# Two results banks in attention over heads, and another order of the turns of a Fourier layer

## The edit

In attention, the results of `mix` go to two banks in turn (`OUT + b % 2`), `mix` waits for the copies of the sums of one sequence before and for the product of two before, VectorE does reciprocal and product one sequence later, and TensorE does the scores ahead of the weights. In the layer step, the turns go by pairs of images, and `v_at` places the transform along h so that an image pair uses only banks that are already turned.

```diff
@@ -283,7 +283,10 @@
 
         def v_at(half, g, img):
 
-            return 4 * half + 2 * g + img // 2, HALF_KY * CH * (img % 2)
+            return 4 * half + 2 * (img // 2) + g, HALF_KY * CH * (img % 2)
+
+        U_ORDER = ((0, 0), (0, 1), (1, 0), (1, 1), (0, 2), (0, 3), (1, 2), (1, 3))
+        U_READY = (3, 4, 7, 8)
 
         def keep_mix(copy, part, st):
             src = PS[:, 2 * part + st, 0:HALF_KY * HALF_KX * OCT].rearrange("p (y x b) -> p y x b", x=HALF_KX, b=OCT)
@@ -389,7 +392,7 @@
                 for half in range(2):
                     for img in range(TILE_IMG):
                         if half == 0:
-                            pe.wait_ge(u_kept, it * 8 + TILE_IMG + img + 1)
+                            pe.wait_ge(u_kept, it * 8 + U_READY[img])
                             pe.sem_inc(passed, 1)
                         for ri in range(2):
                             for g in range(TILES):
@@ -614,17 +617,16 @@
             def layer_step(it, n, layer, last):
                 take_vecs(n, layer + 1)
                 dve.tensor_copy(conv[:, :].unsqueeze(1), q("conv").rearrange("p (l n) -> p l n", n=P)[:, bass.ds(layer, 1), :]).then_inc(conv_ready, 1)
-                for group in range(GROUPS):
-                    for img in range(TILE_IMG):
-                        dve.wait_ge(u_mm, it * 8 + TILE_IMG * group + img + 1)
-                        frm = PS[:, 4 * group + img, :].rearrange("p (h c) -> p c h", h=32)
-                        dve.transpose(U[:, img, KEPT_CH * group:KEPT_CH * (group + 1), :], frm).then_inc(u_kept, 1)
+                for group, img in U_ORDER:
+                    dve.wait_ge(u_mm, it * 8 + TILE_IMG * group + img + 1)
+                    frm = PS[:, 4 * group + img, :].rearrange("p (h c) -> p c h", h=32)
+                    dve.transpose(U[:, img, KEPT_CH * group:KEPT_CH * (group + 1), :], frm).then_inc(u_kept, 1)
                 for half in range(2):
                     for pair in range(TILE_IMG // 2):
                         dve.wait_ge(v_mm, it * 4 + 2 * half + pair + 1)
                         bank, _ = v_at(half, 0, 2 * pair)
                         for g in range(TILES):
-                            frm = PS[:, bank + 2 * g, 0:2 * HALF_KY * CH].rearrange("p (b c k) -> p b k c", b=2, c=CH)
+                            frm = PS[:, bank + g, 0:2 * HALF_KY * CH].rearrange("p (b c k) -> p b k c", b=2, c=CH)
                             kept = dve.transpose(MB[:, HALF_KY * half:HALF_KY * (half + 1), TILE_IMG * g + 2 * pair:TILE_IMG * g + 2 * pair + 2, :].rearrange("p k b x -> p b k x"), frm)
                         kept.then_inc(v_kept, 1)
 
@@ -1464,7 +1466,7 @@
         v_in = [sem(f"v_in_{n}") for n in range(GROUPS)]
         block = ctx.enter_context(nc.Block())
         of_tile = lambda A: A.rearrange("p (c a r n) -> p c r a n", a=4, r=2, n=P)
-        NS, ST, MT, OUT, SUMS = 0, 2, 4, 5, 6
+        NS, ST, MT, SUMS, OUT = 0, 2, 4, 5, 6
         half = lambda r: slice(HALF_P * r, HALF_P * r + HALF_P)
         head = lambda h: slice(2 * HD * h, 2 * HD * h + 2 * HD)
         last_chunk = lambda b: (SEQ * b + SEQ + HALF_P - PIECE - 1) // (8 * P)
@@ -1551,13 +1553,15 @@
                 pe.wait_ge(weighed, b + 1)
                 pe.wait_ge(v_in[b // PER_GROUP], 32)
                 if b >= 1:
-                    pe.wait_ge(divided, b)
+                    pe.wait_ge(sums_moved, b)
+                if b >= 2:
+                    pe.wait_ge(divided, b - 1)
                 for p in range(PIECES):
                     for h in range(HEADS):
                         keys = slice(HALF_P * (h % 2), HALF_P * (h % 2) + PIECE)
                         v = VS[keys, PIECES * b + p, :]
                         now = PT[keys, b % 2, h // 2, SEQ * p:SEQ * p + SEQ]
-                        pe.matmul(ps[head(h), OUT, 0:SEQ], v, now, start=(p == 0), stop=(p == PIECES - 1))
+                        pe.matmul(ps[head(h), OUT + b % 2, 0:SEQ], v, now, start=(p == 0), stop=(p == PIECES - 1))
                         mm = pe.matmul(ps[head(h ^ 1), SUMS, 0:SEQ], t("ones")[keys, 0:2 * HD], now, start=(p == 0), stop=(p == PIECES - 1))
                 mm.then_inc(mixed, 1)
 
@@ -1566,10 +1570,10 @@
             turn_maxima(0)
             scores(1)
             for b in range(BATCH + 1):
+                if b + 2 < BATCH:
+                    scores(b + 2)
                 if b < BATCH:
                     weights(b)
-                if b + 2 < BATCH:
-                    scores(b + 2)
                 if b + 1 < BATCH:
                     turn_maxima(b + 1)
                 if b >= 1:
@@ -1640,19 +1644,19 @@
                 if b == 0:
                     dve.wait_ge(v_stored, 16 * NC)
                     dve.memset(AF[:, TOK:NT * P], 0.0)
-                dve.tensor_tensor(AF[:, SEQ * b:SEQ * b + SEQ], ps[:, OUT, 0:SEQ], SR[:, b % 2, :], ALU.mult).then_inc(divided, 1)
+                dve.tensor_tensor(AF[:, SEQ * b:SEQ * b + SEQ], ps[:, OUT + b % 2, 0:SEQ], SR[:, b % 2, :], ALU.mult).then_inc(divided, 1)
 
             dve.wait_ge(set_up, 1)
             maxima(0)
             shift(0)
             maxima(1)
-            for b in range(BATCH + 1):
+            for b in range(BATCH + 2):
                 if b + 2 < BATCH:
                     maxima(b + 2)
                 if b + 1 < BATCH:
                     shift(b + 1)
-                if b >= 1:
-                    results(b - 1)
+                if b >= 2:
+                    results(b - 2)
             dve.wait_ge(biased, 1)
             for c in range(NC):
                 dve.wait_ge(out_mm, c + 1)
```

## What the kernel has to compute

```python
def spectral_conv(x, w1, w2):                      # in each of 4 layers, 64 images of 64x64, 32 channels
    x_ft = jnp.fft.rfft2(x)
    ...
    out_ft = out_ft.at[:, :, :M1, :M2].set(jnp.einsum('bixy,ioxy->boxy', x_ft[:, :, :M1, :M2], w1))
    out_ft = out_ft.at[:, :, -M1:, :M2].set(jnp.einsum('bixy,ioxy->boxy', x_ft[:, :, -M1:, :M2], w2))
    return jnp.fft.irfft2(out_ft, s=(h, w))

# attention over heads: 64 sequences of 141 tokens
attn = jnp.einsum('bhnd,bhmd->bhnm', q, k) * SCALE
attn = jax.nn.softmax(attn, axis=-1)
out = jnp.einsum('bhnm,bhmd->bhnd', attn, v)
```

## Baseline

| | |
|---|---|
| time, median of 3 runs | 6594.41 us (6585.97 to 6605.61) |
| profiled execution, time and span | 6570.55 us, 6568.8 us |
| TensorE (PE) busy | 5325.3 us, 81% |
| VectorE (DVE) busy | 3341.7 us, 51% |
| ScalarE (ACT) busy | 3600.9 us, 55% |
| attention over heads, first scores to last product (starts) | 5843.3 to 6093.6 us |
| TensorE idle before L400 (along h), until a turn of L621 | 61.2 us in 32 waits |
| TensorE idle before L1560 (mix), until the product of L1643 | 38.8 us in 57 waits |

### One profiled run, no edit

One profiled execution on the slowest core, in us unless ns is written; L12 is line 12 of the kernel. 1 busy time (PEld: TensorE's weight loads), 2 busy tenths in 40 slices (PEclk: granted clock), 3 DMA queues, 4 the chain that ended last, 5 costly groups with the idle time before them and its releaser, 6 DMA issues. The chain is left out here.

```text
span 6568.8 us, 148845 instructions
## 1 busy us (share of the span) xinstructions
PE 5325.3 (81%) x62782; PEld 3258.8 (50%) x62782; DVE 3341.7 (51%) x4638; ACT 3600.9 (55%) x6044; POOL 262.2 (4%) x37
## 2 busy tenths in 40 slices
PE   4887987888788788788698788859999997568576
PEld 2672764675475466367276366523333332246322
DVE  6657566666656666665755666520000001666555
ACT  2646456465645555564645646546666665335343
POOL 0000000000000000000000000000000000000000
PEclk8888889789888888888888988989999999789799
DMA  2110110110110110101011010010000000020000
GB/s 86 42 56 30 60 57 31 45 45 27 60 59 27 60 52 35 60 31 56 31 60 57 31 59 33 25 34 2 2 2 2 2 2 1 1 31 4 1 1 15
DMA packets 47335, 215.58 MB, mean 33 GB/s; under 512 B 38112, under 2 KB 40352, under 8 KB 41120
## 3 DMA queue, kind: packets, MB, share of 16 engines
q1 hardware_dynamic: 46560, 204.39, 8.3%
HBM read 198.66 MB, written 6.98 MB: 31 GB/s over the span
## 5 line engine op out<-in xcount | busy, mean ns | idle before, releaser
L1010 ACT ACTIVATE E<-att_ps 128x512 f32<-128x512 f32 x1278 | 750.3, 593 | 343.6 <-PE att_ps L961 343.4
L357 PE MATMUL PS<-SQ,tab 128*128 128x512 f32 x1280 | 754.0, 680 | 179.3 <-ACT SQ L516 97.6
L455 PE MATMUL PS<-tab,TT 96*128 96x128 f32 x4096 | 791.3, 274 | 0.0
L454 PE MATMUL PS<-Z,conv_now 128*128 128x128 f32 x4096 | 790.1, 274 | 0.0
L454 PEld LDWEIGHTS PS<-Z,conv_now 128*128 128x128 f32 x4096 | 650.5, 190 | 200.1 <-issue 192.4
L973 PE MATMUL att_ps<-E,XB 64*64 64x512 f32 x5112 | 719.8, 603 | 25.0 <-ACT E L1010 17.8
L961 PE MATMUL att_ps<-queries,XP 64*64 64x512 f32 x5112 | 719.7, 592 | 23.6 <-issue 11.4
L579 DVE SCALAR_TENSOR_TENSOR Z<-PS,vecs_now,RS 128x512 f32<-128x512 f32 x640 | 478.4, 747 | 501.5 <-ACT RS L520 500.2
L455 PEld LDWEIGHTS PS<-tab,TT 96*128 96x128 f32 x4096 | 620.0, 191 | 0.0
L516 ACT ACTIVATE SQ<-PS,vecs_now 128x512 f32<-128x512 f32 x640 | 434.2, 681 | 253.5 <-PE PS L455 204.9
L291 ACT COPY Y<-PS 128x288 f32<-128x288 f32 x64 | 41.2, 643 | 881.4 <-PE PS L415 881.4
(11 more groups left out here) (246 smaller groups left out, 7376.7 us busy)
## 6 DMA issues: line engine op xcount, KB each, us to landing
WS<-in_spec SPq DMA_DIRECT2D x32, 4608.0 KB, 14.5
ZW<-in_pix SPq DMA_DIRECT2D x9, 4096.0 KB, 13.4
tpr<-in_tokprm SPq DMA_DIRECT2D x1, 2939.0 KB, 9.4
att<-XP SPq DMA_DIRECT2D x9, 256.0 KB, 4.0
mha_v<-att SPq DMA_DIRECT2D x8, 288.0 KB, 9.6
result<-H SPq DMA_DIRECT2D x1, 2240.0 KB, 12.0
hid<-in_txt SPq DMA_DIRECT2D x4, 308.0 KB, 3.9
hid<-TT SPq DMA_DIRECT2D x64, 16.0 KB
```

Source lines behind the costliest of these rows:

```text
L357: pe.matmul(PS[:, YB + v % VB, :], t("mean"), SQ[:, v % YB, :], start=True, stop=True).then_inc(var_done, 1)
L454: pe.matmul(block, conv[:, :], pixels(ZT, c)[:, HBLK * k:HBLK * k + HBLK, :], start=True, stop=False)
L455: mm = pe.matmul(block, TT[0:HBLK * KRI, g, 4 * j + k, :], table, start=False, stop=True)
L1010: act.activation(E[:, j % 4, :], ps[:, j % 4, :], ACT.Exp, accum_out=SUM[:, j, bass.ds(n, 1)]).then_inc(weighed, 1)
```

## Timing with the edit

Run time stayed within half a per cent, down by 0.45%.

The changed kernel takes 6566.29 us (median of 9 runs, 6550.03 to 6582.99), the kernel before 6596.38 us in as many runs of the same kind: a ratio of 0.9955, 95% interval 0.9939 to 0.9970, or 30 us.

What follows compares the result with a forecast made beforehand. The prediction took attention over heads as bound by a ring of waits and the matmuls along h by their start: 6594 - 38 - 38 = 6518 us, set at 6522 us, with 6485 to 6560 us in 8 cases of 10.

Steps and rivals of the forecast that it cites:

- the wait that attention would lose: Attention over heads: the next mix waits 0.61 us for the product of the sequence before to read the results bank.
- Both terms of 38 us: Gains forecast: attention over heads, 0.62 us for 63 sequences less about 1 us; spectral layers, 1.2 us for 32 steps.
- The ring in attention goes: Attention over heads: with two results banks, reciprocal (1.04 us) and product (0.31 us) leave the ring, which then needs about 2.4 us.
- TensorE then goes at 3.1 us per sequence: Attention over heads: TensorE then sets the pace at about 3.1 us instead of 3.73, with VectorE close behind.
- The matmuls along h lag behind the turns, so their start counts: Spectral layers: matmuls (7.51 us) lag behind turns (4.90 us); starting after the third turn, not the fifth, comes about 1.0 us earlier.
- A shorter pause may cost less clock: Spectral layers: half of the steps may keep more than the 1.0 us, because a shorter pause may cost less clock.
- 1.2 us in each of 32 steps, 38 us: Spectral layers: the earlier start of about 1.0 us, with some clock kept, taken as 1.2 us for 32 steps.
- The chance of faster: Whole kernel: 0.93 for faster by over 0.3%, against 0.05 within 0.3% and 0.02 slower by over 0.3%.

## Review

### Why the prediction was right in direction and wrong in size

Forecast were 6522 us, a gain of 72 against the 6594 then known; the sum behind it took 38 us from attention over heads and 38 from the spectral layers. Measured were 6566.29 us and a gain of 30, outside the range of 6485 to 6560. The direction was right, and so were the wait that attention would lose and the guess about the clock. Both terms of 38 us were too large: each part alone takes 0.22% off the time, about 14 us.

- *The ring in attention goes.* Right. The prediction said that mix, copies, reciprocal and product of one sequence formed a ring, and that a second bank takes reciprocal and product out of it. After the change the list of waits has none of the mix for a product, where it waited 38.8 us in all before. With the attention part alone the kernel took 0.9978 of the time before. The same change moves the scores ahead of the weights, and no run separates the two.
- *TensorE then goes at 3.1 us per sequence.* This is the step that failed, and it cost 24 of the 48 us that the two terms were too large. TensorE's busy time was rightly sized (3.15 us), but TensorE does not get its instructions that fast. It takes 3.52 us per sequence on the mean, and in a window of 50 sequences it was idle 0.41 us of each (177.76 us, 157.34 of them busy), nearly always without waiting for another engine; the idle times mostly lie 126 weight loads apart, at 252 instructions, whatever the instruction is. With the mix cut to 16 of 141 columns TensorE had 21 us less to do in 50 sequences and took as long (180.24 against 180.74 us). With a fifth of the instructions left out (204 of 252) a sequence took 2.94 instead of 3.61 us (TensorE was then busy 98% of the time, and what holds the 2.94 us stays open). It is not that TensorE can't take them faster: at the start of the mixing of modes, in one octet of the run with a later load of the pixels, at full clock, 199 weight loads and 199 matmul records took 3.09 us, 7.8 ns per instruction against 14.3 here. So the supply of instructions sets the pace. The Trainium skill, "Runtime: NRT & Kernel Launch", section "Instruction fetch mechanics", says that instructions come in blocks of 16 KiB, 256 instructions each, and that the cost of crossing a boundary is mostly hidden. The trace agrees on the size (packets of 16,384 bytes, a gap every 252 weight loads and matmuls) and not on the cost: here TensorE mostly stands 0.3 to 0.9 us at each.
- *It could have been read before.* In the kernel before, TensorE waited for the product in 57 of 64 sequences, about 0.7 us each time, and its idle times lay one sequence apart, so attention did not show the arrival of instructions. The mixing of modes did: 114.8 us of "issue", idle time in which TensorE waits for nothing that the profile shows, in 142 gaps, for 18432 weight loads: one gap in 130.

```profile
L415 PE MATMUL PS<-MB,WS x18432: 171/251/273, 141.2 to 4128.4; 64*64 64x8 f32 x199
...
  issue: 114.8, 142
```

- *The matmuls along h lag behind the turns, so their start counts.* This step failed too; it holds only in steps that ran at a lower granted clock. The prediction took all steps after the first one in the trace, where the transform took 7.51 us; in 19 of 32 steps the granted clock was 0.95 or above (2.4 GHz all or nearly all the time), and there it takes 6.02 us. (In the step that the prediction read, the granted clock over the 4.61 us of the first half was 0.67 and then 0.59, not 0.59 throughout.) Started 1.19 us earlier, it stands and waits for the seventh turn, which ends where it ended before, and 0.24 us are left. With turns of half the length it ran through without a stop and ended 1.36 us earlier than in the changed kernel, from a start that was 0.41 us earlier. So the last turns set its end.
- *A shorter pause may cost less clock.* Right, and most of this part's gain, though the prediction gave it as a side reason. Where the transform along w had run at full clock, TensorE stood 2.10 us before the transform along h in the old order, and the granted clock then fell in 10 of 23 steps; with the new order it stood 0.91 us, and it fell in none of 25. In the old order a transform that runs partly at 1.2 GHz ends 12.18 us into the step instead of 10.69. There were 13 steps with a lower clock before and 2 after (17 with the turns put back, 1 to 4 in the other runs with the new order). As an estimate from these numbers, 11 x 1.49 = 16 us of the 22 us (32 x 0.69) by which the transform ends earlier.
- *1.2 us in each of 32 steps, 38 us.* Mis-sized: the transform ended 0.69 us earlier, and the mixing behind it only 0.40, together 13 us. The largest part of what was given back was in layer 4: the transform ended 0.80 us earlier there and the mixing 0.05. The load of the next pixels starts there at a fixed place and runs until about 15.8 us of the step, and the next block of TensorE's instructions comes only near 14.2 us, whether the mixing began at 9.0, 10.4 or 12.1 us. With that load moved behind the mixing, that block came 12.1 to 12.8 us into the step, and the mixing of layer 4 ended 1.81 us earlier.
- *The chance of faster*, 0.93, was rightly high. The range was too narrow because both terms took one limit, TensorE's busy time or its start, as the only one left.

The main cause of the outcome: the change gains by taking reciprocal and product out of the ring and by keeping the clock up in the transform along h, in about equal parts of 14 us; it gains no more because TensorE's instruction supply (3.5 us per 252 instructions) is the next limit in attention, right behind the 3.73 us of the ring, and because the seventh and eighth turns end as late as before.

### What to carry to other kernels

When a wait leaves an engine's path, ask what the engine is given next: a stream of short unrolled matmuls needs instructions as well as columns, and "issue" gaps at a constant number of instructions, here 252, are the sign of it. Here fewer instructions shortened a sequence (2.94 against 3.61 us), and fewer columns in as many instructions did not. A change of order helps a consumer only as far as the last piece it needs comes earlier, so follow the last piece as well as the first; and judge a repeated step by all of its executions, since the first one may run at another clock.

### What was not expected of the hardware

- A data load held up instructions: while 4.19 MB of pixels came in at 353 GB/s over 12 us, the next block of TensorE's instructions started 14.1 to 14.3 us into the step, and with the load elsewhere at 12.1 to 12.8. In one octet TensorE stood 2.78 us in the mixing against 1.04.
- After a transform along w at full clock and a pause of 2.10 us, the transform along h fell to a lower granted clock in 10 of 23 steps (14 of 23 in another run), after pauses of 0.5 to 0.9 us in none of 147 over six runs. The old order's program ran to a fixed pattern otherwise; what decides it in a single step stays open.
- The untouched attention over all tokens differed by 23 us between two executions, nearly as much as the whole change brings.
